# Two token streams gathered together, nine C products on GpSimd, and a local attention layer whose projections are woven into its groups

## The edit

- Both streams of the last two directions are stored in one row of 192 values per token and gathered together by eight indirect DMAs; the flip of the antidiagonal stream is made by reading the identity backwards. The one-hot matrices, the three bf16 parts and their 48 products are gone. TensorE does three keep-busy products ahead of each pair of gathered tiles.
- C products 17, 40, 61, 81, 84, 87, 90, 93 and 94 run on GpSimd, after the dBx product three steps on. Their C rows come by DMA into the two buffers of the decays made ahead. In those steps TensorE makes no replicated C and sums after its side work.
- The first half of a decay that follows a split scan waits for that scan's first half only.
- In the first local layer five of the 13 units are projected ahead of the groups and the others between them. Its keep-busy products move from groups 0 and 1 (8 and 4) to groups 7 (2) and 8 to 13 (3 each). The second local layer keeps its 8 and 4 and has 2 more in each of groups 4 to 7.
- Where the two heads of a group are worked apart, their values are projected once for both.
- In the norm ahead of the second local layer VectorE's product with the flipped image comes after the two small operations on the means.

```diff
-WARM_END = 8
+WARM_END = [3, 3, 3, 3, 8]
-WARM_GROUP = [{0: 8, 1: 4}, {0: 8, 1: 4}]
+WARM_GROUP = [{7: 2, **{g: 3 for g in range(8, 14)}}, {0: 8, 1: 4, **{g: 2 for g in range(4, 8)}}]
+WOVEN = [True, False]
+SPLITS = [g for g in FIRST if FIRST[g] % DA_RING == DA_RING - 1]
+POOL_C = [17, 40, 61, 81, 84, 87, 90, 93, 94]
+EARLY = [5 if WOVEN[n] else len(p.units) for n, p in enumerate(LAYER_PLANS)]
...
@@ sync: the rows of C for GpSimd
+            def load_c(c):
+                k = POOL_C.index(c)
+                _, s, t, _ = place(c)
+                used = [a for a in AHEAD if a < c]
+                if used:
+                    sp.wait_ge(scan_done, used[-1] + 1)
+                if k >= 2:
+                    sp.wait_ge(hC_pool, k - 1)
+                sp.wait_ge(c_out[t], 16)
+                for q in range(2):
+                    sp.dma_start(dAx[LO * q:LO * q + LO, k % 2, :],
+                                 d["bc"][t, BC + q * NS + s].partition_broadcast(LO)).then_inc(csb_in[k % 2], 16)
...
@@ tensor: the steps
             for g in range(STEPS):
                 replicate(g)
-                if g:
+                if g and g - 1 not in POOL_C:
                     total(g - 1)
                 beside(g)
+                if g - 1 in POOL_C:
+                    total(g - 1)
...
@@ tensor: the end of the Mamba stage
-            for n in range(KT // 2):
-                for h in range(2):
-                    antidiagonal(n, h)
-            for kt in range(KT):
-                if kt % (KT // 2) == 0:
-                    pe.wait_ge(back_in[kt // (KT // 2)], 16 * (KT // 2))
-                mm = pe.matmul(img_ps[0:C, bass.ts(kt, P)], back[:, kt, :], ident[:, :],
-                               start=False, stop=kt % (KT // 2) == KT // 2 - 1)
-                if kt % (KT // 2) == KT // 2 - 1:
+            pe.wait_ge(fe_done, KT)
+            for n in range(KT // 2):
+                keep_warm(WARM_END[n], work[:, :])
+                pe.wait_ge(back_in[n], 16 * 2)
+                for kt in (2 * n, 2 * n + 1):
+                    out = img_ps[0:C, bass.ts(kt, P)]
+                    pe.matmul(out, back[:, kt, 0, :], ident[:, :], start=False, stop=False)
+                    mm = pe.matmul(out.rearrange("c (h w) -> c h w", w=HW), back[:, kt, 1, :],
+                                   ident[:, :].rearrange("p (h w) -> p h w", w=HW)[:, :, ::-1],
+                                   start=False, stop=kt % (KT // 2) == KT // 2 - 1)
+                if n % 2:
                     mm.then_inc(img_mm, 1)
...
@@ scalar: decay(q)
-                    act.wait_ge(scan_done, HALVES[q - DA_RING][0] + 1)
+                    last, part_of = HALVES[q - DA_RING]
+                    if last in SPLITS and part_of == 0:
+                        act.wait_ge(scan_mid, SPLITS.index(last) + 1)
+                    else:
+                        act.wait_ge(scan_done, last + 1)
...
@@ gpsimd
+            def times_c(c):
+                k = POOL_C.index(c)
+                pool.wait_ge(csb_in[k % 2], 32 * (k // 2 + 1))
+                pool.wait_ge(scan_done, c + 1)
+                h = hst[:, c % H_RING, :]
+                pool.tensor_tensor(h, h, dAx[:, k % 2, :], ALU.mult).then_inc(hC_pool, 1)
...
                 beside(g)
+                if g - 3 in POOL_C:
+                    times_c(g - 3)
...
-                pool.indirect_dma_start(back[:, kt, :], None, d["feat"],
-                                        bass.IndirectOffsetOnAxis(inv[:, kt:kt + 1], 0)).then_inc(back_in[kt // (KT // 2)], 16)
+                pool.indirect_dma_start(back[:, kt, :, :].rearrange("p i c -> p (i c)"), None, d["feat"],
+                                        bass.IndirectOffsetOnAxis(inv[:, kt:kt + 1], 0)).then_inc(back_in[kt // 2], 16)
...
@@ vector: times_c(g)
+                if g in POOL_C:
+                    return
                 dve.wait_ge(scan_done, g + 1)
-                dve.wait_ge(crep_mm, g + 1)
+                dve.wait_ge(crep_mm, dve_products(g + 1))
...
@@ local layers, tensor
-                for n in range(len(plan.units)):
+                def late(k):
+                    if EARLY[layer] + k < len(plan.units):
+                        project(EARLY[layer] + k)
+
+                for n in range(EARLY[layer]):
                     project(n)
-                all_units(pe, layer)
...
-                for g in range(3):
-                    group_scores(g)
+                group_scores(0)
+                group_scores(1)
+                late(0)
                 group_values(0)
+                late(1)
+                group_scores(2)
+                late(2)
                 for g in range(len(groups)):
...
                     if g + 1 < len(groups):
                         group_values(g + 1)
+                    late(3 + g)
```

More of the change, by code:

```diff
@@ L173, in mamba @@
         e_sp, r_sp = tmp[:, 0, :], tmp[:, 1, :]
[L175 to L180, removed]
+        back = tmp[:, :, :].rearrange("p a l -> p (a l)")[:, 0:KT * 2 * C].rearrange("p (k i c) -> p k i c", k=KT, i=2)
         gate, xg = dtx[0:C, 0, :], dtx[0:C, 1, :]
@@ L273, in mamba @@
         pre_done = sem("m_pre_done")
[L274 to L278, removed]
+        back_in = [sem(f"m_back_in{n}") for n in range(KT // 2)]
         img_mm = sem("m_img_mm")
@@ L714, in decay_ahead @@
                     act.wait_ge(scan_done, AHEAD[n - 2] + 1)
+                used = len([c for c in POOL_C if c < g])
+                if used:
+                    act.wait_ge(hC_pool, used)
                 nc.scalar.activation(dAx[:, n % 2, :], dt[:, i % DT_RING, :], ACT.Exp,
@@ L1185 @@
 YA_AFTER = [8, 4]
+VALUE_SETS = [(layer, g) for layer, p in enumerate(LAYER_PLANS) for g, grp in enumerate(p.groups) if grp.head != 1]
 GN_STEPS = 6
+EARLY = [5 if WOVEN[n] else len(p.units) for n, p in enumerate(LAYER_PLANS)]
 def attention(nc, d, kept):
@@ L1249, in attention, with unit_bank @@
         pT_bank, v_bank = ps_t[:, 0:HALF], ps_t[:, HALF:L]
-        unit_bank = [ps_u, ps_v, pT_bank, v_bank]
+        yb_bank = [ps_s[:, 1, 0:HALF], ps_s[:, 1, HALF:L]]
+        def unit_bank(layer, n):
+            return yb_bank[n % 2] if WOVEN[layer] and n >= 4 else [ps_u, ps_v, pT_bank, v_bank][n % 4]
         g0 = [0, len(LAYER_PLANS[0].groups)]
@@ L1319, in unit_evacuated, with units_upto, last_unit, value_set @@
             eng.wait_ge(unit_done[at % 2], at // 2 + 1)
-        def all_units(eng, layer):
-            total = u0[layer] + len(LAYER_PLANS[layer].units)
+        def units_upto(eng, layer, n):
+            total = u0[layer] + n + 1
             eng.wait_ge(unit_done[0], (total + 1) // 2)
             eng.wait_ge(unit_done[1], total // 2)
+        def last_unit(layer, g):
+            plan = LAYER_PLANS[layer]
+            grp, kinds = plan.groups[g], [u[0] for u in plan.units]
+            if grp.branch < 2:
+                return kinds.index("qa") + grp.qcol // (4 * NQ2)
+            return kinds.index("qb") + grp.qcol // (3 * plan.q3)
+        def value_set(layer, g):
+            return VALUE_SETS.index((layer, g - 1 if LAYER_PLANS[layer].groups[g].head == 1 else g))
+        def last_reader(v):
+            layer, g = VALUE_SETS[v]
+            return g0[layer] + g + (1 if LAYER_PLANS[layer].groups[g].head == 0 else 0)
         def unit_target(layer, n):
@@ L1328, in unit_target @@
             out = {"qa": qa, "qb": qb, "ka": ka, "kb": kb}[which]
-            return out[0:parts, first:first + w], unit_bank[(u0[layer] + n) % 4][0:parts, 0:w], \
+            return out[0:parts, first:first + w], unit_bank(layer, n)[0:parts, 0:w], \
                 HD ** -0.5 if which[0] == "q" else 1.0
@@ L1433, in project @@
                     which, first, w, parts = plan.units[n]
-                    at = u0[layer] + n
-                    if n >= 4:
+                    if WOVEN[layer] and n >= 6:
+                        unit_evacuated(pe, layer, n - 2)
+                    elif n >= 4 and not WOVEN[layer]:
                         unit_evacuated(pe, layer, n - 4)
-                    bank = unit_bank[at % 4]
+                    bank = unit_bank(layer, n)
                     if which == "qa":
@@ L1511, in group_sums @@
                     pe.wait_ge(npT_done, n + 1)
-                    pe.wait_ge(vk_done, n + 1)
+                    v = value_set(layer, g)
+                    pe.wait_ge(vk_done, v + 1)
+                    if grp.branch == 2:
+                        units_upto(pe, layer, len(plan.units) - 1)
                     step = grp.branch + 1
@@ L1609, in _, with unit @@
                 norm(1 + layer)
-                for n in range(len(plan.units)):
-                    if (u0[layer] + n) % 2 == 0:
+                def unit(n):
+                    if n < len(plan.units) and (u0[layer] + n) % 2 == 0:
                         dst, src, scale = unit_target(layer, n)
@@ L1614, in _ @@
                         nc.scalar.mul(dst, src, scale).then_inc(unit_done[0], 1)
```

(23 more changed lines are left out.)

113 lines of the change are left out of this document (50 added, 63 removed).

## The computation

```python
def step(s, inp):                      # Mamba scan, four directions, 16 states
    xt, dtt, bt, ct = inp
    dA = jnp.exp(dtt[:, :, None] * A)
    s = s * dA + (dtt * xt)[:, :, None] * bt[:, None, :]
    return (s, jnp.einsum('bds,bs->bd', s, ct))
...
diag_feat = br(row_tokens[:, idx, :], 2)[:, inv_idx, :]
anti_feat = br(anti_tokens, 3)[:, inv_idx, :]      # then flipped along w
gate = jax.nn.sigmoid((row_feat + col_feat + diag_feat + anti_feat) / 4.0)
return x * gate
...
x = x + _L0_conv_ref(_gn(x), ...)      # the four Mamba directions, C=96, 32x32
x = x + _L1_conv_ref(_gn(x), Wq, Wk, Wv)               # full attention
x = x + _L2_conv_ref(_gn(x), qkv, proj, rpb0..2)       # local attention, windows
x = x + _L3_conv_ref(_gn(x), qkv, proj, rpb0..2)       # 3, 5, 7, dilations 1, 2, 3
```

## Where the time went without the edit

| | us |
|---|---|
| median of 3 runs (lowest to highest) | 589.21 (585.67 to 590.02) |
| the profiled execution: its time, and the span of its slowest core | 591.17, 589.4 |
| spans of the eight cores | 578.1 to 589.4 |
| TensorE, VectorE, GpSimd, ScalarE busy in the span | 504.0, 449.2, 325.8, 296.7 |
| Mamba scan steps in the span, about | 64 to 407 |
| end of the Mamba stage, about | 407 to 434 |
| full attention, first local layer, second local layer, about | 434 to 476, 476 to 545, 545 to 589 |

### Profiler output for the unedited kernel

The page is one execution under the profiler, slowest core; times in us unless marked ns, Lnnn a source line. Parts: engine busy times, 40 slices in busy tenths (PEclk is TensorE's granted clock), DMA queues, the critical chain, the costliest instruction groups (busy, mean ns, idle before and its releaser), DMA issues. The chain is left out here.

```text
span 589.4 us, 6972 instructions; the slowest of 8 cores (578.1 to 589.4 us)
## 1 busy us (share of the span) xinstructions
PE 504.0 (86%) x2410; PEld 269.5 (46%) x2426; DVE 449.2 (76%) x450; ACT 296.7 (50%) x565; POOL 325.8 (55%) x217
## 2 busy tenths in 40 slices
PE   6895499898998976899978667977989999999996
PEld 3332132223333322365323223534667777885794
DVE  2657589999999989899999999997644436541552
ACT  1557567256465583664586433442135516853364
POOL 3156699978967789989849996640510033000400
PEclk9897689999999999799999999999999999958979
DMA  8226687773584754745736486520141000000000
GB/s 205 78 66 122 154 159 116 179 204 83 148 209 107 183 145 126 179 115 143 191 89 184 115 209 166 155 71 8 48 175 50 2 1 1 3 1 0 3 1 14
DMA packets 22355, 61.99 MB, mean 105 GB/s; under 512 B 7184, under 2 KB 8016, under 8 KB 22064
## 3 DMA queue, kind: packets, MB, share of 16 engines
q1 hardware_dynamic: 21552, 60.36, 40.4%
q0 software_dynamic: 768, 1.18, 1.2%
HBM read 59.50 MB, written 1.25 MB: 103 GB/s over the span
## 5 line engine op out<-in xcount | busy, mean ns | idle before, releaser
L908 POOL TENSOR_TENSOR m_dBx<-m_dtx,m_brep 128x1024 f32<-128x1024 f32 x95 | 227.0, 2402 | 54.3 <-DVE m_hst L1030 16.5
L489 PE MATMUL m_acc<-m_hst,ident 128*128 128x512 f32 x384 | 185.5, 607 | 2.0 <-DVE m_zs L1015 2.0
L704 ACT ACTIVATE m_dA<-m_dt,m_aneg 128x512 f32<-128x512 f32 x180 | 117.3, 682 | 134.2 <-DVE m_hst L1034 85.6
L1034 DVE TENSOR_TENSOR_SCAN m_hst<-m_dA,m_dBx 128x1024 f32<-128x1024 f32 x60 | 137.0, 2283 | 10.2 <-ACT m_dA L704 6.0
L1010 DVE TENSOR_TENSOR m_hst<-m_hst,m_crep 128x1024 f32<-128x1024 f32 x96 | 114.9, 1197 | 1.3 <-PE m_crep L475 1.3
L475 PE MATMUL m_crep<-m_cpart,m_pick 128*128 128x512 bf16 x176 | 56.1, 394 | 60.4 <-DVE m_hst L1010 51.1
L489 PEld LDWEIGHTS m_acc<-m_hst,ident 128*128 128x128 f32 x384 | 74.4, 195 | 66.3 <-issue 48.9
L1570 POOL COPY t_xw<-t_xnp 97x100 f32<-97x100 f32 (+2 forms) x66 | 15.6, 290 | 104.7 <-DVE t_xnp L1685 104.7
L475 PEld LDWEIGHTS m_crep<-m_cpart,m_pick 128*128 128x128 bf16 x192 | 12.2, 98 | 124.4 <-DVE m_hst L1010 94.8
L1041 DVE TENSOR_TENSOR_SCAN m_hst<-m_dA,m_hst,m_dBx 128x512 f32<-128x512 f32 x30 | 38.5, 1283 | 1.2 <-ACT m_dA L704 0.2
L1037 DVE TENSOR_TENSOR_SCAN m_hst<-m_dA,m_dBx 128x512 f32<-128x512 f32 x30 | 36.5, 1216 | 2.7 <-POOL m_dBx L908 2.7
(11 more groups left out here) (276 smaller groups left out, 733.0 us busy)
## 6 DMA issues: line engine op xcount, KB each, us to landing
m_brep<-bc SPq DMA_DIRECT2D x192, 256.0 KB, 4.2
t_table<-in_table SPq DMA_DIRECT2D x1, 1526.0 KB, 7.5
m_cw<-in_convw SPq DMA_DIRECT2D x2, 672.0 KB, 8.3
t_table<-in_table SPq DMA_DIRECT2D x1, 1045.5 KB, 9.9
m_cres<-m_bcs SPq DMA_DIRECT2D x6, 128.0 KB, 2.3
m_hst<-in_w_in SPq DMA_DIRECT2D x1, 672.0 KB, 5.2
m_wout<-in_wout SPq DMA_DIRECT2D x1, 576.0 KB, 8.9
m_brep<-in_inv_flip SPq DMA_DIRECT2D x1, 512.0 KB, 3.7
```

The costliest lines, as they stand in the source:

```text
L489: mm = pe.matmul(half(acc, h), ident[:, :], half(hst[:, g % H_RING, :], h), start=s == 0, stop=s == NS - 1)
L704: nc.scalar.activation(dA_half(q), half(dt[:, i % DT_RING, :], h), ACT.Exp, scale=aneg[:, t, j, s:s + 1]).then_inc(dA_done, 1)
L908: pool.tensor_tensor(dBx[:, g % B_RING, :], dtx[:, i % DTX_RING, :], brep[:, g % R_RING, :], ALU.mult).then_inc(dBx_done, 1)
L1034: dve.tensor_tensor_scan(out, dA[:, a:a + L], inp, 0.0, ALU.mult, ALU.add).then_inc(scan_done, 1)
```

## Expected

Scan steps were taken as bound by VectorE, the first local layer as keeping TensorE busy without a gap. Terms -10 (scan), -2.5 (Mamba stage's end) and -5 (local layers) sum to -17.5, so 571.7 us; predicted 572, 8 in 10 between 564 and 581.

## Measured

Run time went down by 1.5%.

The changed kernel takes 580.75 us (median of 20 runs, 577.6 to 590.7) beside 589.24 us for the kernel before (20 runs): ratio 0.9853, 95% interval 0.9827 to 0.9879, so 8.5 us or 1.5% faster. In the profiled execution it takes 582.71 us; the cores' spans are 567.4 to 580.9 us.

What follows compares the result with a forecast made beforehand.

Steps and rivals of the forecast that it cites:

- Nine C products to GpSimd, counted as -10: Scan steps: moving nine of VectorE's 96 C products, 1.20 us each, removes 10.8 us of its work; counted as -10.
- GpSimd has room ... against 54.3 us of idle before dBx: Scan: nine C products at about 2.40 us cost GpSimd 22 us, which fits its 54.3 us of idle before dBx.
- GpSimd living off its lead in the last steps: Last 14 scan steps: three steps cost GpSimd about 10 us and VectorE about 9, so GpSimd uses up its lead.
- End of the Mamba stage, counted as -2.5: Mamba stage's end: one-hot products dropped, each image half closes alone, the first half's work under remaining gathers; -2.5 us.
- Local layers, counted as -5: Both local layers: -8 us together if the clock holds, about zero if not; counted as -5.
- The clock: First local layer: granted clock drops to 0.50 from about 519 to 535 us; staying at full clock saves about 8.
- The 12 products taken out at the layer's start: First local layer: keep-busy products cost 0.29 us each; 20 added and 12 taken out, together +2.3 us.
- weaving as -1: First local layer: weaving saves perhaps 1 us.
- The strongest way to the other side: GpSimd falls behind in the scan, TensorE's clock drops in the gathers, added products run at half speed: 592 us; slower 0.05.

## Looking back

### Why the prediction was right in direction and range, and where its sum missed

I forecast 572 us (564 to 581); it took 580.75, at the edge of the range. The sum was -17.5 us, the measured difference -8.5.

**The main cause of the outcome.** The gain is made of small pieces, and the piece that was to be the largest, the nine C products at -10, brings a quarter to two fifths of that, because the three of them that stand beside other work of GpSimd lose more than they save. On the mean of the cores of one profiled execution the end of the Mamba stage gives 2.2 us, the first local layer 2.6, the second 0.7, and the scan steps 3.5 us with the last product and gate another 0.6.

What the nine are worth was measured with all C products back on VectorE. Steps 18 to 95 took 275.2 us, with the nine on GpSimd 274.4, 273.3 and 273.5 (three kernels with that same Mamba stage), before 276.1: 0.8 to 1.9 us. Behind the last scan they bring 0.6 to 1.1, and in the gathers 1.1, as without them the end of the stage took 22.7 us and not 21.6. That is 2.5 to 4 us, and over whole executions the mean of the cores was 3.3 us lower with them; by the slowest core it was 5.4, with an interval of 2 to 9. Letting the decays wait only for a split scan's first half brings 1.3 (with that undone as well, 276.5).

About half of the 3.5 us in the steps, 1.8, lies in the first 17, where cores of one run differ by up to 7.5 us. It is not explained, and it is not of these two changes: with both undone the first steps took 70.3 us, as in the changed kernel, and 72.0 before. The new gathers, the values made once for two heads and the norm's new order were not undone one by one, so their shares are those of their stages.

**Nine C products to GpSimd, counted as -10: the step that failed.** The price of one was right on both engines (1.12 us off a step, 2.35 us on GpSimd). What failed was the step "GpSimd has room ... against 54.3 us of idle before dBx": the idle time was a sum over the whole scan, and the three products of the side stages stand where there is none. With those three back on VectorE steps 18 to 95 took 270.4 us, so they cost 2.9 to 4.0 us (though that kernel as a whole took 592 to 601 us, as some of its cores ran the first local layer at half clock). The largest part is step 48, 4.97 us before and 7.22 after: GpSimd works 27.39 of 27.50 us in the stretch that ends in the residue of C, ScalarE's cast waits for it, and the decays wait behind the cast; one product more there is its whole 2.36 us. The other two are given back one or two steps on: step 20 to ScalarE's softplus work, and step 65, 3.31 us before and 3.37 to 5.39 after, because product 61 moved dBx products onto a scan with both inputs in SBUF, which then took 4.36 us on one core and 3.1 on five instead of 2.28, and because on three cores the replicated C stood behind TensorE's sum of that product.

**GpSimd living off its lead in the last steps.** It was said that in the last 14 steps three steps cost GpSimd about 10 us and VectorE 9, so that it uses up its lead. The mechanism was right: against none on GpSimd the last six bring 4.8 us of the 5.6 that five shorter steps should. But the rate of loads was left out of it: three steps pass in 9 us instead of 10.2, with a C row on top. Windows of the slowest core (us, then busy us of TensorE, its weight loads, VectorE, ScalarE and GpSimd, clock, DMA share, GB/s), first the changed kernel, then the kernel before:

```profile
355.00:400.00 45.00, 36.64 (x105) 18.13 (x105) 42.00 (x29) 20.02 (x32) 39.30 (x18) 0.96 0.94 198
```
```profile
355.00:400.00 45.00, 36.52 (x113) 17.78 (x114) 44.83 (x32) 18.55 (x30) 25.96 (x11) 1.00 0.45 122
```

The DMA engines are busy 94% of the time instead of 45%. GpSimd waits for loads of B 33.4 and 34.7 us over all steps on this core and one other and 16.7 to 24.6 on the other six (7.9 to 19.4 on all eight before). The C rows are not the whole reason: with no C product on GpSimd, and so no C rows, the same two cores waited 32.5 and 26.4 us and the others 6.8 to 14.3; and of the 33.4 only 7.7 lie in the last 16 steps, against 6.8 on that core without C rows. The end shows what a late load does (changed kernel, slowest core):

```profile
397.93 2.34 POOL L929 TENSOR_TENSOR m_dBx<-m_dtx,m_brep 128x1024 f32<-128x1024 f32 x1 [1.73 <-DMA m_brep<-bc]
...
400.24 4.64 POOL L918 TENSOR_TENSOR m_hst<-m_hst,m_dAx 128x1024 f32<-128x1024 f32 x2
...
402.63 2.90 PE L506 MATMUL m_acc<-m_hst,ident 128*128 128x512 f32 x4 [2.83 <-POOL m_hst L918]
405.32 1.06 PE L489 MATMUL m_crep<-m_cpart,m_pick 128*128 128x512 bf16 x2
...
406.49 1.22 DVE L1038 TENSOR_TENSOR m_hst<-m_hst,m_crep 128x1024 f32<-128x1024 f32 x1 [3.89 <-PE m_crep L489]
```

A late load delays the last dBx, this the two C products behind it in GpSimd's queue, these TensorE's sums, and the last replicated C stands behind the sums, so VectorE waits 3.89 us for it. From the last scan's end to the end of the last C product it is 5.1 us here, 1.2 to 1.3 on five of the other cores. That the loads were late because the DMA engines are that full is not shown; no run took the C rows' loads away by themselves, and with no C rows at all this core waited nearly as long.

**End of the Mamba stage, counted as -2.5.** Right in size: 23.8 to 21.6 us, and the first half of the image closes under the last gathers, as was said; its statistics end 4 us ahead of the second half's, before they were 2 us apart. But with no C products on GpSimd only 1.1 of the 2.2 us were left, by later landings of the gathered tokens, which the forecast did not have. TensorE's granted clock did not fall there.

**Local layers, counted as -5, measured -3.3.** The clock: I took the core that the page shows, whose clock stood at 0.50 for 17.1 us of the first local layer; on the mean of the cores it was 11.9 us, so 6 to save instead of 8. The 20 late keep-busy products of that layer did hold the clock (0.6 us at 0.50), but they cost 4.6 us (the layer took 59.3 us without them where the clock held, 63.9 with them) and gave back 3.5: without them the layer's mean was 62.8 us. The 12 products taken out at the layer's start were booked as time saved (-3.5) and weaving as -1. Unwoven and with those 12 the layer took 60.6 us at full clock, woven without them 59.3: -1.3 for both terms that I had at -4.5. So most of the 12 had cost nothing. With the local layers' order and keep-busy products put back as they were the kernel took 579.67 us, ratio 0.9857 against 0.9853, so none of this reaches the total. What the first local layer gained, 2.6 us, it gained without them (its mean was 63.9 us either way); what stays of the change in it is that the values of two heads are made once. How much of the 2.6 us this brings is open: the clock also stood at 0.50 for less time in that run, 7.7 us on the mean against 11.9 before, and on cores with the same 13.7 us at 0.50 the layer took 67.7 us before and 65.9 and 66.8 then. The second layer's new norm order and its one shared value product are worth 1.2 us (37.3 us before and 36.1 with the eight late products out, both with the clock at 0.50 for under 0.5 us). The eight products cost 1.8 (37.9) and keep the clock up: without them the layer's mean was 39.8 us, with them 38.4.

**The strongest way to the other side**, GpSimd falling behind and the clock dropping in the gathers, happened by a small part: GpSimd's gain shrank, but in the side stages more than by its falling behind at the end, and the clock held in the gathers.

### What to carry to other kernels

An engine's idle time in a profile's row is a sum over stages; before moving work to it, open a window over the very stretch, and ask what its queue ends in there. A product of 2.4 us moved to an engine that was idle a fifth of the time cost its whole length where that engine had ten operations in a row that a scan was waiting for.

An in-order queue carries one engine's delay to another: a sum that waits for GpSimd holds up all that stands behind it in TensorE's queue, here the replicated C for which VectorE then waited 3.89 us.

A keep-busy product costs its own time wherever the engine doesn't wait. Put the price of all of them, at full clock, against the time at half clock on the mean of the cores, not on the one core that the page shows.

### What the hardware showed that was not expected

**Two SBUF inputs on VectorE shut GpSimd out, or the other way round.** The six scans with their decay in SBUF take 2.28 to 5.78 us in the changed kernel on core 2, the whole scans with it in PSUM 2.28 throughout. The time for which one is shut out stands in its own duration and not in its wait: 4.36 us for the scan on that core, 9.0 for three dBx products on the others. The 16.5 us that GpSimd waits for such scans in the kernel before (the releaser L1030 in the row of dBx on its page) are another thing: in two places the program makes a dBx product wait until such scans are done. C product 61 pushed dBx products into the second of these gaps, onto a scan that had been alone there.

**The granted clock depends on more than the code of the layer.** In the kernel with only the last six products on GpSimd the first local layer, instruction for instruction that of the changed kernel, ran at 0.50 for 54.6 us on two of eight cores (86.7 us instead of 64.2), and its five runs took 592.19 to 600.91 us; in none of the other kernels' traces was the clock down for longer than 17.1 us in that layer. What sets it off was not found. The Trainium skill, page TensorE: Matmul & The Clock Gate, section What's actually happening, has two levels of the clock only, and says that the watching of the gate doesn't start with the kernel, so that the point of change differs from run to run. The first agrees with the windows, where values between 0.50 and 1.00 stand only at the edges of a fall. The second fits that the eight cores of one execution of the kernel before had 9.2 to 17.1 us at 0.50 in that layer, but this does not show it.

**Steps repeat to 0.03 us on all eight cores** in 71 of 95 steps of the changed kernel and 83 of the kernel before, although DMA, TensorE and the clock differ from core to core. A single longer step can therefore be looked up in one trace; the few steps that do differ between the cores, such as 65, have to be read on each of them.
